# A graph network's feed-forward phase: adding gathered rows in SBUF, a stored sum from an earlier phase, shared norm arithmetic

## The edit

`edge_products` of the second layer gets a side task: SyncE loads the 80 tiles of `x1`, GpSimd adds `ln2_b`, two tiles for each edge tile, and SyncE stores the sum to a new DRAM tensor `xb_d`. `node_ffn` loads `xb` from there instead of making it. Its gather adds the edge rows to the loaded `x` by DMA, in place; rows of nodes without edges fall outside the bounds and are skipped. The three norms, each at its own lag, use one square root over three columns, one reciprocal and one shift a step.

```diff
@@ edge_products
+            if shifted:                                          # SyncE, after W.load(sp)
+                sp.dma_start(shift[:], shifted[0].partition_broadcast(P)).then_inc(shift_loaded, 16)
+                def copy(t):
+                    if t.exists(NT):
+                        b = t.slot(4)
+                        if t.reuses(4):
+                            sp.wait_ge(nodes_out[b], 16 * t.turn(4))
+                        sp.dma_start(nodes[:, b, :], rows(table, t.m)).then_inc(nodes_in[b], 16)
+                    t = t.back(2)
+                    if t.exists(NT):
+                        b = t.slot(4)
+                        sp.wait_ge(shift_done, t.m + 1)
+                        sp.dma_start(rows(shifted[1], t.m), nodes[:, b, :]).then_inc(nodes_out[b], 16)
+                tiles(sp, NT, 2, copy)
...
                 gather(nc, t, order.other_idx, table, xo[:, r, :], g_other[r])
                 gather(nc, t, order.key_idx, table, xk[:, r, :], g_key[r])
+                if shifted:
+                    if t.m == 0:
+                        pool.wait_ge(shift_loaded, 16)
+                    for m in (2 * t.m, 2 * t.m + 1):
+                        pool.wait_ge(nodes_in[m % 4], 16 * (m // 4 + 1))
+                        nc.gpsimd.tensor_tensor(nodes[:, m % 4, :], nodes[:, m % 4, :], shift[:], ALU.add).then_inc(shift_done, 1)
@@ StepNorms (new): chunk and moments as in Norm, with one tile for three norms
+    def root(self, act, step, parts):
+        r = step.slot(self.ring)
+        for n, t in parts:
+            act.wait_ge(self.averaged[n], t.m + 1)
+        self.nc.scalar.activation(self.dev[:, r, :], self.mv[:, r, :, 1], ACT.Sqrt, bias=self.eps).then_inc(self.rooted, 1)
+    def invert(self, dve, step):
+        r = step.slot(self.ring)
+        dve.wait_ge(self.rooted, step.m + 1)
+        self.nc.vector.reciprocal(self.rs[:, r, :], self.dev[:, r, :]).then_inc(self.inverted, 1)
+    def shift(self, dve, step):
+        r = step.slot(self.ring)
+        dve.wait_ge(self.inverted, step.m + 1)
+        self.nc.vector.scalar_tensor_tensor(self.shifts[:, r, :], self.mv[:, r, :, 0], -1.0, self.rs[:, r, :],
+                                            ALU.mult, ALU.mult).then_inc(self.shifted, 1)
@@ node_ffn, SyncE
                     if t.reuses(8):
-                        sp.wait_ge(xb_done, t.m - 7)
+                        sp.wait_ge(z1_done, t.m - 7)
                     sp.dma_start(x[:, r, :], rows(s.x1, t.m)).then_inc(loaded[r], 16)
+                t6 = t.back(6)
+                if t6.exists(NT):
+                    r = t6.slot(8)
+                    if t6.reuses(8):
+                        sp.wait_ge(y3_done, t6.m - 7)
+                    sp.dma_start(xb[:, r, :], rows(s.xb, t6.m)).then_inc(xb_loaded[r], 16)
@@ node_ffn, GpSimd
-                    gather(nc, t, order.place, s.edge_out, g[:, r, :], gathered[r])
+                    nc.gpsimd.indirect_dma_start(out=x[:, r, :], out_offset=None, in_=s.edge_out,
+                                                 in_offset=bass.IndirectOffsetOnAxis(ap=order.place[:, t.m:t.m + 1], axis=0),
+                                                 bounds_check=SLOTS - 1, oob_is_err=False, compute_op=ALU.add).then_inc(gathered[r], 16)
...
-                    nc.gpsimd.tensor_tensor(xb[:, t7.slot(8), :], x[:, t7.slot(8), :], b2n[:], ALU.add).then_inc(xb_done, 1)
@@ node_ffn, VectorE
-                    nc.vector.tensor_tensor(y[:, r, :], x[:, t.slot(8), :], g[:, r, :], ALU.add).then_inc(y_done, 1)
+                    r = t.slot(8)
+                    dve.wait_ge(gathered[r], 16 * t.turn(8) + 16)
+                    norms.chunk(t, 0, x[:, r, :])
...
-                for n, k in scaled:
-                    n.invert(dve, k)
+                if before.exists(NT + 12):                       # before = t.back(2)
+                    norms.invert(dve, before)
...
-                for n, k in scaled:
-                    n.shift(dve, k)
+                if before.exists(NT + 12):
+                    norms.shift(dve, before)
@@ node_ffn, ScalarE
+                if t2.exists(NT + 12):
+                    act.wait_ge(norms.shifted, t2.m + 1)
...
-                for n, k in ((n2, t8), (n1, t), (n3, t12)):
-                    if k.exists(NT):
-                        n.root(act, k)
+                if t.exists(NT + 12):
+                    norms.root(act, t, [(n, k) for n, k in ((0, t), (1, t.back(8)), (2, t.back(12))) if k.exists(NT)])
```

More of the change, by code:

```diff
@@ L1215, in _, with edge_products @@
             tiles(pe, ET, 0, second_pass, U)
-def edge_products(nc, s, order, name, table, w_other, w_key, values, scores, dots=None):
+def edge_products(nc, s, order, name, table, w_other, w_key, values, scores, dots=None, shifted=None):
     attention = dots is None
@@ L1237, in edge_products @@
         s_done, s_read = f.sem("s_done"), f.sem("s_read")
+        if shifted:
+            nodes, shift = f.sb("nodes", [P, 4, D]), f.sb("shift", [P, D])
+            shift_loaded, shift_done = f.sem("shift_loaded"), f.sem("shift_done")
+            nodes_in, nodes_out = ([f.sem(f"nodes_{n}{b}") for b in range(4)] for n in ("in", "out"))
         if attention:
@@ L1255, in _ @@
             W.load(sp)
+            if shifted:
[12 more added lines that the diff above has]
+                tiles(sp, NT, 2, copy)
+                for b in range(4):
+                    sp.wait_ge(nodes_out[b], 16 * (NT // 4))
             if not attention:
@@ L1648, in _, with __init__, chunk, moments @@
             tiles(pe, NT, 6, step, U)
+class StepNorms:
+    def __init__(self, nc, f, s, count, ring):
+        self.nc, self.f, self.ring, self.eps = nc, f, ring, s.eps
+        self.st, self.mv = f.sb("norm_st", [P, ring, count, 6]), f.sb("norm_mv", [P, ring, count, 2])
+        self.dev, self.rs, self.shifts = (f.sb(f"norm_{n}", [P, ring, count]) for n in ("dev", "rs", "shifts"))
+        self.chunked = [f.sem(f"norm_chunked{n}") for n in range(count)]
+        self.averaged = [f.sem(f"norm_averaged{n}") for n in range(count)]
+        self.rooted, self.inverted, self.shifted = f.sem("norm_rooted"), f.sem("norm_inverted"), f.sem("norm_shifted")
+    def chunk(self, step, n, x):
+        self.nc.vector.bn_stats(self.st[:, step.slot(self.ring), n, :], x).then_inc(self.chunked[n], 1)
+    def moments(self, dve, step, n, t):
+        r = step.slot(self.ring)
+        dve.wait_ge(self.chunked[n], t.m + 1)
+        dve.sem_inc(self.f.passed_dve, 1)
+        self.nc.vector.bn_aggr(self.mv[:, r, n, :], self.st[:, r, n, :]).then_inc(self.averaged[n], 1)
+    def root(self, act, step, parts):
[8 more added lines that the diff above has]
+    def shift(self, dve, step):
+        r = step.slot(self.ring)
+        dve.wait_ge(self.inverted, step.m + 1)
+        self.nc.vector.scalar_tensor_tensor(self.shifts[:, r, :], self.mv[:, r, :, 0], -1.0, self.rs[:, r, :],
+                                            ALU.mult, ALU.mult).then_inc(self.shifted, 1)
+    def apply(self, step, n, out, x):
+        r = step.slot(self.ring)
+        return self.nc.scalar.activation(out, x, ACT.Identity, bias=self.shifts[:, r, n:n + 1], scale=self.rs[:, r, n:n + 1])
 def node_ffn(nc, s, order):
@@ L1656, in node_ffn @@
         U, F1 = 8, DFF + 1
-        x, g, y, z1 = (f.sb(n, [P, r, D]) for n, r in (("x", 8), ("g", 4), ("y", 4), ("z1", 2)))
+        x, z1 = (f.sb(n, [P, r, D]) for n, r in (("x", 8), ("z1", 2)))
         zt = f.sb("zt", [P, 4, D])
@@ L1660, in node_ffn @@
         z2, gained, xb, y3, z3 = (f.sb(n, [P, r, D]) for n, r in (("z2", 2), ("gained", 2), ("xb", 8), ("y3", 4), ("z3", 2)))
-        g2, b2n = f.sb("g2", [P, D]), f.sb("b2n", [P, D])
+        g2 = f.sb("g2", [P, D])
         gcol, bcol, b1, bias1 = f.sb("gcol", [P, KC]), f.sb("bcol", [P, KC]), f.sb("b1", [DFF, 1]), f.sb("bias1", [DFF, 1])
@@ L1665, in node_ffn @@
         diag = f.sb("diag", [P, KC, P])
-        n1, n2, n3 = (Norm(nc, f, s, n, 4) for n in ("n1", "n2", "n3"))
+        norms = StepNorms(nc, f, s, 3, 4)
         ps_t = [f.psum(f"t{b}", [P, D]) for b in range(2)]
@@ L1671, in node_ffn @@
         loaded = [f.sem(f"loaded{b}") for b in range(8)]
-        gathered = [f.sem(f"gathered{b}") for b in range(4)]
+        gathered = [f.sem(f"gathered{b}") for b in range(8)]
+        xb_loaded = [f.sem(f"xb_loaded{b}") for b in range(8)]
         stored = [f.sem(f"stored{b}") for b in range(2)]
-        y_done, z1_done, turned, zt_done, h_done, relu_done, f_done = (f.sem(n) for n in (
-            "y_done", "z1_done", "turned", "zt_done", "h_done", "relu_done", "f_done"))
-        z2_done, gain_done, xb_done, y3_done, z3_done = (f.sem(n) for n in ("z2_done", "gain_done", "xb_done", "y3_done", "z3_done"))
+        z1_done, turned, zt_done, h_done, relu_done, f_done = (f.sem(n) for n in (
+            "z1_done", "turned", "zt_done", "h_done", "relu_done", "f_done"))
```

(72 more changed lines are left out.)

## The program it belongs to

```python
def _L1_gnn_ref(h, src, dst, Wq, Wk, Wv, Wo, ln1_g, ln1_b, ln2_g, ln2_b, W1, b1, W2, b2):
    q = (h @ Wq).reshape(n, H, DK); k = (h @ Wk).reshape(n, H, DK); v = (h @ Wv).reshape(n, H, DK)
    e = jnp.einsum('ehd,ehd->eh', k[src], q[dst]) / np.sqrt(DK)
    attn = ...                                     # softmax over the edges of one dst
    a = segment_sum(attn[:, :, None] * v[src], dst).reshape(n, DM)
    o = a @ Wo
    x = _layernorm(h + o, ln1_g, ln1_b)
    f = relu(x @ W1 + b1) @ W2 + b2
    return _layernorm(x + f, ln2_g, ln2_b)
...
x = _layernorm(x + _L1_gnn_ref(x, src, dst, ...), axis=-1)
```

## The kernel as it stood

| what | before |
|---|---|
| device time, median of 3 (lowest to highest) | 2973.74 us (2973.31 to 2977.11) |
| the profiled execution: its time, its span | 2975.51 us, 2973.7 us |
| busy over the span: PE, DVE, ACT, POOL | 2312.1, 1914.9, 1136.2, 1202.0 us |
| mean granted TensorE clock | 0.883 |
| `ffn_x` load of 256 KB, issue to landing, median | 2.7 us |
| `ffn_g` gather, issue to landing, median | 3.9 us |
| `ffn_gained` on POOL, median; `ffn_xb` on POOL, median | 1268 ns, 1712 ns |

### Its profile

How to read it: one execution, slowest core, us unless ns; L and a number is a source line. 1 busy time by engine, 2 the same in 40 slices (tenths; PEclk the granted TensorE clock), 3 DMA queues, 4 the chain that set the end, 5 groups by cost and what they waited for, 6 DMA issues and landing times. The chain is left out here.

```text
span 2973.7 us, 42071 instructions
## 1 busy us (share of the span) xinstructions
PE 2312.1 (78%) x10808; PEld 1717.7 (58%) x10808; DVE 1914.9 (64%) x4810; ACT 1136.2 (38%) x2419; POOL 1202.0 (40%) x1006
## 2 busy tenths in 40 slices
PE   3329959997999938969888849945776679999375
PEld 2217748885888836756666648842422268888232
DVE  8828859994222345549999955566699932222578
ACT  0003338994222213327666633310077732222023
POOL 1745426773222200018777733300199822221136
PEclk7659979998999978989888879977899989999687
DMA  1133347773122102135444333301599941111225
GB/s 43 38 113 118 121 137 230 245 229 137 57 60 60 56 19 84 63 122 170 147 148 147 120 133 107 106 21 46 203 339 357 346 139 57 56 56 49 75 79 178
DMA packets 176385, 372.56 MB, mean 125 GB/s; under 512 B 37848, under 2 KB 41930, under 8 KB 175516
## 3 DMA queue, kind: packets, MB, share of 16 engines
q1 hardware_dynamic: 125748, 214.14, 21.0%
q0 software_dynamic: 50560, 157.58, 17.6%
HBM read 243.48 MB, written 128.21 MB: 125 GB/s over the span
## 5 line engine op out<-in xcount | busy, mean ns | idle before, releaser
L577 POOL DMA_INDIRECT qkv_xo<-x_d,other_idx x80 | 76.0, 950 | 532.8 <-PE qkv_ps_tk L566 505.0
L1300 DVE TENSOR_TENSOR qkv_prod<-qkv_ps_k,qkv_q 128x512 f32<-128x512 f32 x80 | 55.3, 692 | 314.0 <-PE qkv_ps_k L559 314.0
L577 POOL DMA_INDIRECT ffn_g<-edge_out_d,place x80 | 96.1, 1202 | 300.2 <-DMA ffn_b2n<-in_ln_b 280.2
L1340 ACT ACTIVATE values<-qkv_ps_v 128x512 f32 (+1 forms) x80 | 47.8, 597 | 392.8 <-PE qkv_ps_v L559 392.8
L577 POOL DMA_INDIRECT res_g<-edge_out_d,place x80 | 111.4, 1392 | 213.5 <-DMA res_shift<-in_gat_b 198.0
L1289 DVE TENSOR_TENSOR qkv_x_o_lo<-qkv_ps_to,qkv_x_o_hi 128x512 fp32r<-128x512 f32 x80 | 55.3, 692 | 178.0 <-ACT qkv_x_o_hi L1328 177.9
L1507 PE MATMUL res_ps_y<-res_x,packed 128*128 128x512 f32 x160 | 91.5, 654 | 82.9 <-DMA res_g<-edge_out_d,place 48.3
L392 POOL DMA_INDIRECT table_d<-pay,slot x80 | 114.1, 1426 | 66.0 <-issue 66.0
L1827 PE MATMUL ffn_ps_f<-ffn_w,ffn_hid 65*128 65x512 f32 x160 | 95.5, 680 | 58.1 <-ACT ffn_hid L1791 56.2
L1564 POOL TENSOR_TENSOR sage_y<-sage_x,sage_half 128x512 f32<-128x512 f32 x80 | 103.8, 1297 | 85.3 <-ACT sage_z L631 67.2
L876 ACT ACTIVATE agg_hi<-agg_ps_t 128x512 fp32r<-128x512 f32 x80 | 47.9, 598 | 227.6 <-PE agg_ps_t L566 227.6
(11 more groups left out here) (320 smaller groups left out, 7651.7 us busy)
## 6 DMA issues: line engine op xcount, KB each, us to landing
edge_out_d<-agg_o SPq DMA_DIRECT2D x80, 256.0 KB, 2.0
sage_x<-in_x SPq DMA_DIRECT2D x80, 256.0 KB, 3.2
x_d<-sage_z SPq DMA_DIRECT2D x80, 256.0 KB, 2.7
ffn_x<-x_d SPq DMA_DIRECT2D x80, 256.0 KB, 2.7
x_d<-ffn_z SPq DMA_DIRECT2D x80, 256.0 KB, 2.0
res_x<-x_d SPq DMA_DIRECT2D x80, 256.0 KB, 5.0
x_d<-res_z SPq DMA_DIRECT2D x80, 256.0 KB
out<-res_z SPq DMA_DIRECT2D x80, 256.0 KB
```

Source lines behind the costliest of these rows:

```text
L577: nc.gpsimd.indirect_dma_start(out=out, out_offset=None, in_=table, in_offset=bass.IndirectOffsetOnAxis(ap=idx[:, t.m:t.m + 1], axis=0)).t ...
L1300: nc.vector.tensor_tensor(prod[:, b, :], ps_k[:], q[:, b, :], ALU.mult).then_inc(k_read, 1)
```

## Expected

VectorE was taken to bound the feed-forward phase at 5.0 us a tile, the new loop then giving 4.5. Saving 34 us less 8 us at the edge products' start gave 26 us: forecast 2948 us, range 2916 to 2977.

## On the chip

Change in run time: +0.46%.

The changed kernel took 2988.88 us (median of 6 runs, 2984.83 to 2992.16), the kernel before 2974.51 us beside it. The ratio is 1.0046, with a 95% interval from 1.0033 to 1.0059: slower by some 14 us, where 26 us of gain were forecast.

A forecast was written before the change was run, and what follows sets the result against it.

The forecast's parts named there:

- 26 us of gain: Whole kernel: 34 us saved in the feed-forward phase less some 8 us lost at the start of the first edge products.
- VectorE would fall to about 3.5 us a tile: Feed-forward phase: with additions, reciprocals and shifts removed or shortened, VectorE needs about 3.5 us a tile, below TensorE.
- The new loop would take 7 to 9 us for two tiles, so a tile 4.5 us: Feed-forward phase: `xb` load waits for the addition two tiles earlier, holding up `x` load, gather and `gained`; 4.5 us taken.
- the 34 us: Feed-forward phase: saving forecast from 68 tiles at 0.5 us each, with a tile at 4.5 us instead of 5.0.
- the terms as they were put: Feed-forward loop: queueing about 1 us, load 2.7 or more, gather issue 1,238 ns, `gained` 1.3 us, VectorE 1 us.
- 68 tiles in 340 us, so 5.0 us a tile before: Feed-forward phase of the kernel before: VectorE sets the pace, busy 332.47 us of 340, at 5.0 us a tile.
- TensorE at 4.2 us a tile would be the next limit: Feed-forward phase: TensorE, busy 286.51 us at clock 0.87, is the next limit; the full step to 4.2 us not forecast.
- The start of the edge products would lose some 8 us: First edge products: second tile's gather waits for the shift and two node tiles queued behind the weights, delaying first products.
- The additions and 40 MB hide in the rest of the edge products: First edge products: TensorE busy 297.29 of 305 us, so two GpSimd additions a tile and 40 MB hide after the start.
- The strongest way to the slower side was a late accumulating gather, at 5.3 us a tile: Feed-forward phase: gather landing much later than 3.9 us holds a tile at 5.3 us; kernel about 3002 us.

## Afterwards

### Why the prediction was wrong

The main cause of the outcome: the change did take work off VectorE, but the new `xb` load stood in SyncE's queue where it had to wait for an addition only two tiles back, and the next `x` load stood behind it. This closed a loop, from that addition through the `xb` load, the store, the `x` load, the gather and `gained` to the addition two tiles on. One round took 10.16 us, so 5.1 us a tile, about the 5.3 us that VectorE had set before. With that one load queued three tiles later, and all else left as changed, the kernel took 2909.5 us instead of 2988.88; with it queued one tile earlier, 3253.29 us. Since the feed-forward phase kept its length, a delay at the start of the edge products, which was forecast but too small, was the whole net effect.

- *VectorE would fall to about 3.5 us a tile.* Right: 229.32 us busy for 64 tiles in 340 us, 3.6 us a tile. The remaining addition fell to 0.7 us, as it no longer meets the addition that GpSimd made there: in the kernel before it took 0.65 us where it ran clear of GpSimd, and 1.66 us where that addition ran beside it for 1.1 of the 1.66.
- *The new loop would take 7 to 9 us for two tiles, so a tile 4.5 us.* This step failed, and with it the 34 us. The chain was named, but its load was put at 2.7 us or more, the median landing in the kernel before, and nothing was put for the way from the landing to the gather. In the round that was followed, the `x` load is issued 1.09 us after the `xb` load and 0.56 us after the store, and its gather starts 5.04 us after its issue; the median landing was 4.0 us, and 0.7 to 0.8 us went by from a landing to the gather that waited for it. This term alone is 2.3 us of the 2.9 by which the round exceeds the terms as they were put (7.2 us). Gather and `gained` took 2.87 us instead of 2.5, the queueing 1.27 us instead of 1. The loop came to 10.16 us, and the phase ran at 5.2 us a tile on average.
- *68 tiles in 340 us, so 5.0 us a tile before.* Too low a start: the window held tiles of a faster beginning. The additions came every 3.9 to 4.0 us up to 1397.64 us, and every 5.3 us from 1408.81 to 1696.62 us. At 1402.00 us one addition met two GpSimd instructions and took 3.19 us, and the 55 after it each met GpSimd's addition. VectorE was 98% busy at either pace, but the difference of 1.4 us is that of two additions that lasted longer beside GpSimd (0.65 to 1.66 us, and the one of `x` and the gathered row, at the median, 0.69 to 1.09 us). So VectorE did set the pace, and part of it was this meeting. The 5.2 us a tile of the changed kernel equal the slower pace.
- *TensorE at 4.2 us a tile would be the next limit.* It was not reached in the changed kernel. With the loop open, a tile took 4.1 us, and TensorE was busy 224 of 250 us: 3.7 us a tile. Its granted clock was 0.95 there, and 0.87 in the 340 us of the kernel before that the 4.2 came from.
- *The start of the edge products would lose some 8 us.* Right in mechanism, too small in size. The second tile was turned 13.7 us later (718.68 against 704.94); with the additions moved behind two more gathers the kernel took 2972.79 us, 16 us less than the changed kernel when each is set against the kernel before. The estimate named the queue behind the weights, but too little was left for the node loads, the first of which landed 6.0 us after its issue at 703.93, and for the first two additions, 3.30 us: the second tile's gather went out at 713.52 us, before at 698.07.
- *The additions and 40 MB hide in the rest of the edge products.* Right: with the additions only made later, the next phase begins as early as in the kernel before (first gather at 1316.4 us against 1316.6).
- *The strongest way to the slower side was a late accumulating gather, at 5.3 us a tile.* A pace of 5.2 us came, but from another link, and it was no loss against the kernel before. With the gather untouched and the `xb` load queued three tiles later, a tile took 4.1 us.

The median landing of the `x` load was 4.0 us in the changed kernel, where it goes out right behind the `xb` load and the store, and 3.2 us with the `xb` load queued three tiles later, where it goes out right behind the store alone, the `xb` load 2.5 us or more ahead of it; and that at 210 GB/s against 170 (1400 to 1650 us). The Trainium skill, "DMA: Bandwidth & Descriptors", section "Queues, rings and completion order", says that on each DMA engine descriptors are consumed in ring order. These landings agree with it, but they do not separate order from traffic: with the `xb` load one tile earlier, again right ahead of the `x` load, the median was 3.5 us at 98 GB/s.

What stays open: what sets the 4.1 us a tile that is left. TensorE is 90% busy there, but the gather still waits 37.7 us for an older addition and 23.4 us for `x`. How the gain divides between the gather that adds, the stored sum and the shared norms was not tried, nor whether the kernel before would have kept its 3.9 us a tile if only the meeting of VectorE and GpSimd had been avoided.

### What to carry to other kernels

A program that issues its transfers in order, as SyncE's here, passes the wait of one on to all behind it. For each load that waits for a buffer, ask which tile's work frees it and what stands behind it in the queue, and price the circle by landings in that position and up to the start of what waits for them, not by a lone load's landing. Queueing the load nearer to its reader can open the circle with the same buffers: three tiles did it here. Side work put into another phase may hide in its steady part and still cost its first wait in full, so let the phase's own first transfers go ahead of it. And look at the spacing of one instruction along a phase before you take a mean: the kernel before had two paces.

### What the runs showed of the hardware

In the kernel before, VectorE's addition of `gained` and `xb` (L1758) lasted longer whenever GpSimd's product (L1720) or addition (L1725) ran beside it for a microsecond or more. At 1402.00 us the pace changed for the next 55 tiles:

```profile
1397.64 0.65 DVE L1758 TENSOR_TENSOR ffn_y<-ffn_gained,ffn_xb 128x512 f32<-128x512 f32 x1
...
1399.72 1.27 POOL L1725 TENSOR_TENSOR ffn_xb<-ffn_x,ffn_b2n 128x512 f32<-128x512 f32 x1
...
1402.00 3.19 DVE L1758 TENSOR_TENSOR ffn_y<-ffn_gained,ffn_xb 128x512 f32<-128x512 f32 x1
...
1402.15 1.27 POOL L1720 TENSOR_TENSOR ffn_gained<-ffn_z,ffn_g 128x512 f32<-128x512 f32 x1
...
1403.37 1.26 POOL L1725 TENSOR_TENSOR ffn_xb<-ffn_x,ffn_b2n 128x512 f32<-128x512 f32 x1
...
1408.21 1.71 POOL L1725 TENSOR_TENSOR ffn_xb<-ffn_x,ffn_b2n 128x512 f32<-128x512 f32 x1
...
1408.81 1.66 DVE L1758 TENSOR_TENSOR ffn_y<-ffn_gained,ffn_xb 128x512 f32<-128x512 f32 x1
```

The addition ends 0.56 us after the last GpSimd instruction beside it in the first meeting (1405.19 against 1404.63) and 0.55 us in the second (1410.47 against 1409.92), as if it had waited for that to end. Why the additions kept meeting from then on was not tried.

The shared shift, a VectorE instruction over 3 columns, took 155 ns at the median, but 460 ns on average in the feed-forward stretch of the changed kernel. Eleven of its 92 instances last 2.21 to 2.25 us, and each of them ends 0.02 to 0.03 us after a GpSimd product beside it:

```profile
1520.75 1.56 POOL L1791 DMA_INDIRECT ffn_x<-edge_out_d,place  x1 [0.16 <-issue]
1521.40 2.25 DVE L1714 SCALAR_TENSOR_TENSOR ffn_norm_shifts<-ffn_norm_mv,ffn_norm_rs 128x3 f32<-128x3 f32 x1
...
1521.83 1.79 POOL L1799 TENSOR_TENSOR ffn_gained<-ffn_z,ffn_g 128x512 f32<-128x512 f32 x1
```

It ends at 1523.65, `gained` at 1523.62. The Trainium skill, "SBUF — State Buffer", section "Who interferes with whom", says that a VectorE instruction with two SBUF inputs contends with a GpSimd instruction that reads SBUF, as these two are. The trace agrees, with 2.25 us against 0.15. Which of the two was issued first, the records do not settle.

By the same lines `gained` itself hardly became slower, though its median rose from 1,268 to 1,788 ns: its record begins 0.48 us before that of the gather ends, and both together last 2.87 us, which is 1.56 and 1.31.

TensorE's clock fell in a pause. In the changed kernel the two products of `ffn_hid` took 1.02 us at 1517.49; after a pause of 3.83 us they took 2.07 us at a granted clock of 0.50, the lower of the two levels (1.2 GHz); six microseconds later the same two took 1.02 us at 1.00, the upper level (2.4 GHz). The timeline, then the windows of both stretches (span, busy us and instructions of PE, PEld, DVE, ACT and POOL, clock, DMA share, GB/s):

```profile
1524.84 2.07 PE L1897 MATMUL ffn_ps_f<-ffn_w,ffn_hid 65*128 65x512 f32 x2 [3.83 <-ACT ffn_hid L1862]
...
1530.94 1.02 PE L1897 MATMUL ffn_ps_f<-ffn_w,ffn_hid 65*128 65x512 f32 x2
```

```profile
1524.84:1526.91 2.07, 2.07 (x3) 1.04 (x4) 1.98 (x7) 1.95 (x4) 0.00 (x0) 0.50 0.53 194
1530.94:1531.96 1.02, 1.02 (x6) 0.54 (x5) 1.02 (x3) 0.28 (x1) 0.00 (x0) 1.00 0.83 211
```

The mean granted clock of 1400 to 1650 us was 0.86 with the loop closed once in two tiles, 0.68 with it closed once a tile, and 0.95 with it open.
